# A Flamingo block of autocorrelation attention and mixture of experts: token numbers scattered by DMA, Newton's steps on GpSimd, three experts' weights converted during the attention

### What is the reference?

```python
corr = irfft(rfft(q) * conj(rfft(k)), n=L)            # autocorrelation attention
mean_value = corr.mean(axis=(1, 2))
_, index = top_k(mean_value.mean(axis=0), top_k)
tmp_corr = softmax(mean_value[:, index])
for i in range(top_k):
    agg = agg + take(v, (pos + index[i]) % L) * tmp_corr[:, i]
x = x + tanh(g_xattn) * (agg @ Wo.T + bo)              # q comes from layernorm(x), k and v from ctx

y = layernorm(x)                                       # feed-forward: 2 shared, 8 routed experts
raw = y @ centroids.T
top_idx = top_k(sigmoid(raw + routing_bias), 2)
top_w = softmax(sigmoid(raw)[top_idx])
shared = sum over 2 of gelu(y @ Wfc_sh.T) @ Wproj_sh.T
routed = sum over the 2 chosen of top_w * (gelu(y @ Wfc_r.T) @ Wproj_r.T)
x = x + tanh(g_ffn) * (y + shared + routed)
```

### What does the change do?

In both normalisations of batches 1 to 3, VectorE makes the statistics and the first guess of the inverse root; three Newton steps (four before) and the scaling go to GpSimd, where the second normalisation's store and residual follow. The one-hot matrices, by which a matmul turned slots into token numbers, are replaced by 32 indirect DMAs, which write each token's number to its slot in DRAM, and one load. The weights of three experts (one before) are converted by the end of the attention: a shared one, the other shared one and a routed one. The front takes both shared experts for batches 2 and 3, back to back, and the first one alone for batches 0 and 1; the second shared expert of batches 0 and 1 is left for the end. The combines are regrouped and begin with batch 2. The row of the lags' weights is skewed by a DMA that reads it from on-chip memory, without a copy in DRAM. The routing is cut into smaller pieces and begins at an earlier unit. Buffers move with it: the normalised rows into the fifth routed expert's region, part of the staging into the region of the transposed tokens.

```diff
+GROUPS = [((0, 0),), ((0, 1),), ((0, 2), (1, 2)), ((0, 3), (1, 3)), ((1, 0),), ((1, 1),)]
+UNITS = [(e, b, f) for group in GROUPS for e, b in group for f in range(KF)]
...
-WORDER = [0, 1, 2, 3, 4, NE + 1, 5, 6, 7, 8]
+WORDER = [0, NE + 1, 1, 2, 3, 4, 5, 6, 7, 8]
 PIECES_ALL = len(WORDER) * NPIECE
+FRONT = 3 * NPIECE
...
-PIECES = [0] * KF + [2] * (4 * KF) + [1] * KF
-assert sum(PIECES) == PIECES_ALL - NPIECE
+PIECES = [0] * 4 + [1] * 7 + [0] * 8 + [2] * 20 + [1] + [1] * 8
+assert len(PIECES) == UNITS_A and sum(PIECES) == PIECES_ALL - FRONT
+
+
+COMBINES = [0] * 3 + [3, 2] * 6 + [2]
+assert len(COMBINES) == UNITS_C and sum(COMBINES) == 2 * NT
...
+            for p in range(SHORT):
+                piece(p)
+            sp.wait_ge(s.ubias_done, 1)
...
+                for p in range(RING + 4 * b, RING + 4 * (b + 1)):
+                    piece(p)
 
             sp.wait_ge(s.crow_ready, 2)
-            sp.dma_start(crow_d[:, 0:SKEW - 1], crow[:, 0:SKEW - 1]).then_inc(s.crow_out, 16)
-            sp.wait_ge(s.crow_out, 16)
             for b in range(B):
-                cskew = bass.AP(crow_d.tensor, crow_d.offset + b * SKEW, [[1, P], [1, L]])
+                row = crow[b:b + 1, :]
+                cskew = bass.AP(row.tensor, row.offset, [row.ap[0], [1, P], [1, L]])
...
+            def newton(b, m):
+
+                t = slice(b * TB, (b + 1) * TB)
+                var, y, z = rstd[:, t, 0], rstd[:, t, 2], rstd[:, t, 3]
+                pool.wait_ge(s.rstd_req, m + 1)
+                for step in range(3):
+                    plink(pool.tensor_tensor(z, y, y, ALU.mult))
+                    plink(pool.tensor_tensor(z, z, var, ALU.mult))
+                    plink(pool.tensor_scalar(z, z, -0.5, 1.5, ALU.mult, ALU.add))
+                    plink(pool.tensor_tensor(y, y, z, ALU.mult))
+
+            def normalised(b):
+
+                newton(b, b - 1)
+                if b >= 2:
+                    pool.wait_ge(s.xnt_done, KD * (b - 1))
+                for n in range(b * TB, (b + 1) * TB):
+                    pool.tensor_scalar(xn[:, n % (2 * TB), :], xres[:, n, :], mv[:, n, 0:1], rstd[:, n, 2:3], ALU.subtract, ALU.mult).then_inc(s.xn_ready, 1)
...
+            def normalise(b):
+
+                newton(b, B + b - 2)
+                t = slice(b * TB, (b + 1) * TB)
+                plink(pool.tensor_tensor(rstd[:, t, 3], mv[:, t, 0], rstd[:, t, 2], ALU.mult))
+                plink(pool.tensor_scalar(rstd[:, t, 3], rstd[:, t, 3], -1.0, None, ALU.mult))
+                if b > 1:
+                    pool.wait_ge(s.xt_done, 2 * (b - 1))
+                    pool.wait_ge(yn_out[b % 2], 16 * (b // 2))
+                for n in range(b * TB, (b + 1) * TB):
+                    pool.tensor_scalar(yn[:, n % (2 * TB), :], xres[:, n, :], rstd[:, n, 2:3], rstd[:, n, 3:4], ALU.mult, ALU.add).then_inc(s.norm_ready, 1)
+                pool.wait_ge(s.norm_ready, b * TB)
+                store(b)
...
+            for b in range(1, B):
+                normalised(b)
+            pool.wait_ge(s.norm_lead, 2)
+            pool.wait_ge(s.norm_first, 2)
+            store(0)
+            normalise(1)
             residual(0)
-            pool.wait_ge(s.mix_done, 2 * B)
-            pool.iota(row_ramp, [[1, P]], base=0, channel_multiplier=0, allow_small_or_imprecise_dtypes=True)
-            pool.iota(chunk_ramp, [[1, CHUNKS]], base=0, channel_multiplier=0, allow_small_or_imprecise_dtypes=True)
-            pool.iota(token, [[P, NT]], base=1, channel_multiplier=1, allow_small_or_imprecise_dtypes=True).then_inc(s.ramps_ready, 1)
-            for b in range(1, B):
-                residual(b)
-
+            normalise(2)
+            residual(1)
+            normalise(3)
+            residual(2)
+            residual(3)
+
+
+            pool.wait_ge(s.tok_clear, 16)
+            pool.wait_ge(s.place_ready, 1)
+            for n in range(NT):
+                for k in range(2):
+                    pool.indirect_dma_start(tok_d, bass.IndirectOffsetOnAxis(place[:, n, k:k + 1], 0), tok[:, n:n + 1], None).then_inc(s.tok_out, 16)
+            pool.wait_ge(s.tok_out, 16 * 2 * NT)
+            pool.dma_start(gidx[:, :].bitcast(I32), tok_d.rearrange("(p a) o -> p (a o)", a=CHUNKS)).then_inc(s.tok_in, 16)
+            pool.wait_ge(s.tok_in, 16)
+            pool.wait_ge(s.table_ready, 1)
...
-            def inverse():
-
-                pe.wait_ge(s.hot_ready, 5)
-                for m in range(2 * NT):
-                    last = mm(ps[:, 7, 400:400 + CHUNKS], hot_row[:, m, :], hot_chunk[:, m, :], start=(m == 0), stop=(m == 2 * NT - 1))
-                last.then_inc(s.inv_done, 1)
...
             mixjob(1)
-            mixjob(2)
             xtpair(0, 0)
             xtpair(0, 1)
             for m in range(AHEAD):
                 up(m)
-            mixjob(3)
+            mixjob(2)
             for m in range(UNITS_A):
                 if m + AHEAD < UNITS_A:
                     up(m + AHEAD)
                 down(m)
-                if m in (1, 2):
-                    xtpair(1, m - 1)
-                if m in (5, 6):
-                    xtpair(2, m - 5)
-                if m in (8, 9):
-                    xtpair(3, m - 8)
-                if m == 11:
+                if m == 1:
+                    mixjob(3)
+                if m in (3, 5, 7):
+                    xtpair((m - 1) // 2, 0)
+                    xtpair((m - 1) // 2, 1)
+                if m == 9:
                     logits()
-                if m == 16:
+                if m == 13:
                     totals()
-                if m == 18:
+                if m == 14:
                     places()
-                if m == 25:
-                    inverse()
...
+            def rsqrt_guess(b, scale):
+
+                t = slice(b * TB, (b + 1) * TB)
+                var, y = rstd[:, t, 0], rstd[:, t, 2]
+                link(v.tensor_scalar(var, mv[:, t, 1], EPS, 1.0 / scale ** 2, ALU.add, ALU.mult))
+                return v.tensor_scalar(y.bitcast(I32), var.bitcast(I32), -0.5, float(RSQRT), ALU.mult, ALU.add)
+
             def rstds(b, scale):
 
                 t = slice(b * TB, (b + 1) * TB)
                 var, y, z = rstd[:, t, 0], rstd[:, t, 2], rstd[:, t, 3]
-                link(v.tensor_scalar(var, mv[:, t, 1], EPS, 1.0 / scale ** 2, ALU.add, ALU.mult))
-                link(v.tensor_scalar(y.bitcast(I32), var.bitcast(I32), -0.5, float(RSQRT), ALU.mult, ALU.add))
-                for step in range(4):
+                link(rsqrt_guess(b, scale))
+                for step in range(3):
...
+                    for p in range(4 * (b - 1), 4 * b):
+                        low(p)
...
-            for p in range(4):
-                low(p)
             uevac(2)
             uevac(3)
+            for p in range(16, FRONT):
+                low(p)
...
+            def norm2_first():
+                v.wait_ge(s.x2_ready, TB)
+                rows_stats(0)
+                rstds(0, SC)
+                t = slice(0, TB)
+                v.scalar_tensor_tensor(out=rstd[:, t, 3], in0=mv[:, t, 0], scalar=-1.0, in1=rstd[:, t, 2],
+                                       op0=ALU.mult, op1=ALU.mult).then_inc(s.norm_req, 1)
+                v.wait_ge(s.norm_req, 1)
+                for n in range(TB - 2):
+                    v.tensor_scalar(yn[:, n, :], xres[:, n, :], rstd[:, n, 2:3], rstd[:, n, 3:4], ALU.mult, ALU.add).then_inc(s.norm_lead, 1)
...
+                rsqrt_guess(b, SC).then_inc(s.rstd_req, 1)
...
+            def slot_places():
+
+                v.wait_ge(s.slots_ready, 2)
+                link(v.tensor_scalar(row_u[:, :, :], slots[:, :, :], P - 1, None, ALU.bitwise_and))
+                link(v.tensor_scalar(place[:, :, :], slots[:, :, :], 7, None, ALU.logical_shift_right))
+                v.scalar_tensor_tensor(out=place[:, :, :], in0=row_u[:, :, :], scalar=float(CHUNKS), in1=place[:, :, :],
+                                       op0=ALU.mult, op1=ALU.add).then_inc(s.place_ready, 1)
...
-            circulant(0)
-            circulant(1)
-            for p in range(4, NPIECE):
-                low(p)
+            for b in range(B):
+                circulant(b)
             mixed(0)
-            norm2(0)
-            circulant(2)
-            circulant(3)
-            mixed(1)
+            norm2_first()
             xtlow(0, 0)
             xtlow(0, 1)
-            mixed(2)
+            mixed(1)
             norm2(1)
-            split(0, 0)
-            split(0, 1)
-            mixed(3)
-            split(0, 2)
+            for m in range(AHEAD):
+                split(0, m)
             for m in range(UNITS_A):
-                if m % KF == KF - 1 and m < UNITS_A - 1:
+                if m in (4, 6, 8):
+                    xtlow(m // 2 - 1, 0)
+                    xtlow(m // 2 - 1, 1)
+                if m + AHEAD < UNITS_A:
                     split(0, m + AHEAD)
-                    if m < B * KF:
```

(224 more changed lines are left out.)

139 lines of the change are left out of this document (50 added, 89 removed).

### Where does the old version spend its time?

The page is one execution under the profiler, slowest core; times in us unless marked ns, Lnnn a source line. Parts: engine busy times, 40 slices in busy tenths (PEclk is TensorE's granted clock), DMA queues, the critical chain, the costliest instruction groups (busy, mean ns, idle before and its releaser), DMA issues.

```text
span 553.6 us, 10961 instructions
## 1 busy us (share of the span) xinstructions
PE 492.9 (89%) x3732; PEld 375.5 (68%) x3733; DVE 295.9 (53%) x705; ACT 268.1 (48%) x528; POOL 86.4 (16%) x121
## 2 busy tenths in 40 slices
PE   5897987886996928999899999999999998989994
PEld 4465664554664616566788988889899886866663
DVE  1988588874767898777532223222322232223574
ACT  0244241544774826686555445544555544445440
POOL 1000002142000000300311121112110101003773
PEclk9979998997998969899999999999999999899998
DMA  7802343021234335645201111111111111001444
GB/s 233 309 0 72 101 147 119 2 76 39 76 119 149 115 114 153 190 142 164 77 21 47 49 43 52 44 50 46 48 51 37 39 49 39 19 21 56 145 141 136
DMA packets 30700, 48.89 MB, mean 88 GB/s; under 512 B 4836, under 2 KB 15076, under 8 KB 30664
## 3 DMA queue, kind: packets, MB, share of 16 engines
q1 hardware_dynamic: 25016, 36.85, 20.4%
q0 software_dynamic: 3984, 11.41, 7.2%
q10 hardware_dynamic: 1664, 0.15, 0.2%
HBM read 37.77 MB, written 10.63 MB: 87 GB/s over the span
## 4 chain that ended last, share of the span: by engine, by line
PE 65%; DVE 22%; ACT 4%; issue 4%; DMA 2%; POOL 2%; POOLq 0%; SPq 0%; DVEq 0%; ACTq 0%
PE ps L706 20%; PE ps L723 19%; PE ps L622 9%; PE ps L641 8%; PE ps L512 3%; DVE hs L1156 2%; DVE wr L1088 2%; DVE xres L1296 2%; POOL rt L431 2%; DVE stats L986 2%; PE ps L656 2%; DVE xres L1135 1%; ACT hs L867 1%; DMA rt<-yslot_d,slots 1%; ACT ps L864 1%
## 5 line engine op out<-in xcount | busy, mean ns | idle before, releaser
L1156 DVE SCALAR_TENSOR_TENSOR hs<-ps,hs 128x512 f16<-128x512 f32 (+1 forms) x156 | 100.0, 642 | 204.6 <-ACT hs L867 204.4
L864 ACT ACTIVATE ps<-ps 128x512 f32<-128x512 f32 (+1 forms) x156 | 84.9, 544 | 119.7 <-PE ps L622 66.6
L706 PE MATMUL ps<-rt,wr 128*128 128x256 f16 (+1 forms) x1104 | 123.0, 259 | 6.6 <-DVE hs L1156 4.0
L867 ACT ACTIVATE hs<-ps 128x512 f16<-128x512 f32 (+1 forms) x156 | 87.2, 559 | 64.2 <-PE ps L723 62.1
L723 PE MATMUL ps<-wr,hs 128*128 x936 | 117.4, 274 | 0.0
L706 PEld LDWEIGHTS ps<-rt,wr 128*128 x1104 | 98.3, 98 | 22.4 <-issue 10.5
L723 PEld LDWEIGHTS ps<-wr,hs 128*128 128x128 f16 x936 | 89.5, 98 | 11.9
L421 POOL DMA_INDIRECT rt<-yn_d,gidx x39 | 38.6, 989 | 305.0 <-PE ps L656 210.4
L641 PE MATMUL ps<-wr,hs 128*128 128x256 f16 x384 | 51.4, 288 | 17.1 <-DVE xres L1296 16.5
L641 PEld LDWEIGHTS ps<-wr,hs 128*128 128x128 f16 x384 | 39.3, 103 | 31.8 <-DVE hs L1156 18.3
L622 PE MATMUL ps<-xt,wr 128*128 128x512 f16 x192 | 48.2, 390 | 7.4 <-DVE xt L1150 7.4
(11 more groups left out here) (221 smaller groups left out, 447.6 us busy)
## 6 DMA issues: line engine op xcount, KB each, us to landing
stage<-in_W SPq DMA_DIRECT2D x48, 256.0 KB, 3.0
ws<-in_W SPq DMA_DIRECT2D x20, 256.0 KB, 3.0
yslot_d<-stage SPq DMA_DIRECT2D x16, 256.0 KB, 2.1
wr<-in_W SPq DMA_DIRECT2D x12, 256.0 KB, 2.7
wr<-in_ctxT SPq DMA_DIRECT2D x4, 512.0 KB, 10.6
xres<-in_x SPq DMA_DIRECT2D x4, 512.0 KB, 10.2
yn_d<-ws POOLq DMA_DIRECT2D x4, 512.0 KB, 3.4
out_y<-xres SPq DMA_DIRECT2D x4, 512.0 KB, 3.2
```

What stands on the lines that cost most here:

```text
L706: last = mm(ps[:, n % RH, f * cols:(f + 1) * cols], wtile(w, a, k, (FU * g + f) * P, P), xst[:, j % RR, c, k, 0:cols], start=(m == 0), sto ...
L864: act.activation(ps[:, n % RH, 0:cols], ps[:, n % RH, 0:cols], ACT.Gelu, scale=1.0 / (SC * SC)).then_inc(s.g_ready, 1)
L867: act.activation(hs[:, n % RH, 0, 0:cols], ps[:, n % RH, 0:cols], ACT.Copy, scale=SC).then_inc(s.hi_done, 1)
L1156: v.scalar_tensor_tensor(out=hs[:, n % RH, 1, 0:cols], in0=ps[:, n % RH, 0:cols], scalar=SC, in1=hs[:, n % RH, 0, 0:cols], op0=ALU.mult, o ...
```

### How long did it take before?

| | |
|---|---|
| median of three runs | 555.84 us (555.14 to 556.02) |
| profiled execution | 555.4 us, span 553.6 us |
| PE busy | 492.9 us (89%) |
| VectorE (DVE) busy | 295.9 us (53%) |
| ScalarE (ACT) busy | 268.1 us (48%) |
| GpSimd (POOL) busy | 86.4 us (16%) |
| DMA | 48.89 MB, mean 88 GB/s |

### What happened to the run time?

Slower: a run takes 2.4% more time than it did.

The changed kernel takes 568.39 us (median of four runs, 567.11 to 570.54) against 555.49 us (553.8 to 556.02): a ratio of 1.0242, 95% interval 1.02 to 1.0283. It is slower, by 12.9 us. The forecast was 538 us.

A forecast was written before the change was run, and what follows sets the result against it. The prediction took TensorE to be short of input behind a busy VectorE, and the end to be set by GpSimd's gathers. It summed 555.8 - 5 (up to the first unit) - 12 (idle regained) to about 538 us, range 527 to 549.

The forecast's parts named there:

- slower outcome of about 560 us: Attention and front: GpSimd's Newton steps take twice as long or more and earlier weights delay the skewed band; slower, chance 0.08.
- TensorE is short of input in the front: Stretches 118 to 130 and 160 to 240 us: TensorE idles 25.3 us of 92, VectorE is busy; 12 us back.
- hold TensorE at the eighth unit: Front: Newton steps of three batches in a row on GpSimd hold up TensorE at about the eighth unit.
- 5 us gained up to the first unit: Before the front's first unit: 5 us gained, also because the third mixing product no longer stands ahead of it.
- GpSimd's Newton steps at 0.28 us: Normalisations on GpSimd: fourteen small operations at 0.28 us per batch, beside four at 0.55 us, about 6 us together.
- priced at 0.55 us: Normalisations on GpSimd: four operations per batch at 0.55 us each, beside the fourteen small ones.
- the 8 us forecast: Normalisation work moved to GpSimd: some 8 us per batch, with the waits between its operations.
- The scatters cost 40 us on GpSimd, well ahead of the first gather: Token-number writes on GpSimd: 32 times 0.96 us and gaps, some 40 us, well before the first gather needs them.
- The end stays set by 32 gathers, so the new order of the combines gives nothing: Last stage: 32 gathers on GpSimd set the end, so reordering the combines gains nothing.

### Why was the prediction wrong?

It forecast 538 us (its sum, 555.8 - 5 - 12, comes to 538.8), and 568.39 us was measured. The main cause is one line of the change for which the sum had no term: the four DMAs that skew the lags' row now read it from on-chip memory, each from a single partition. There 256 KB leave at 27 GB/s and take 9 to 10 us, and the four follow one another: the last circulant (the matrix, made from a skewed row, by which a batch's values are mixed) is made at 115.2 us, against 92 us in the kernel before, where it was not waited for. The first mix waits for the last circulant, since the change puts all four circulants ahead of it, and moves from 83.75 to 116.15 us. With the row back through DRAM and all else as changed the kernel took 543.45 us, 24.9 us less; with the direct read alone in the kernel before it took 575.52 us instead of 554.29 us; with four loads of the same size, also on-chip but with a partition for each row, the changed kernel took 541.25 us (one run, which mixes with other weights). That last run also took away the shift by 4 bytes from row to row, so the direct read is shown as the cause, and the single partition is its likely reason.

The Trainium skill states a limit that fits ("SBUF — State Buffer", section "Door 1: The DMA port swizzle"): each on-chip port that a transfer's partitions reach gives about 27.2 GB/s, and partitions 0 to 3 lie on one port. By that, an estimate, a load of 256 KB takes 9.6 us and the four take 39 us on one port. The trace agrees: 27 GB/s move through 30 us, and the circulants, which wait for the landings, start at 86.4, 96.2, 106.1 and 115.2 us. In the kernel the four rows lie in partitions 0 to 3. No run here tells one partition from one port.

The prediction did allow for a slower outcome of about 560 us, but by another mechanism, GpSimd's Newton steps at twice their price, and these cost no more than was priced. The kernel with the row through DRAM and two combines in every unit took 538.34 us, the figure of the forecast; that is luck, for there the front gave back more than the 12 us forecast and the stage ahead of it did not give the 5.

Point by point:

- "TensorE is short of input in the front": right, and the size was too small. Of 25.3 us idle, half (12 us) was to come back. From the first unit up to the first routed matmul the kernel before takes 173.4 us, the changed one 153.3 us. TensorE's waits from 100 to 275 us before sum to 29.2 us (16.9 + 7.4 + 2.4 + 1.3 + 0.6 + 0.6), in the same work after (127 to 282 us) to 8.8 us (2.6 + 1.6 + 1.3 + 1.0 + 0.9 + 0.6 + 0.5 + 0.3). The largest of each:

```profile
PE ps L641 <- DVE xres L1296: 16.9, 5, 11.0
PE ps L663 <- DVE rt L1267: 2.6, 1, 2.6
```

  In the kernel before 16.3 of these 16.9 us are two waits, which end at 171.5 and 205.8 us, for VectorE to add a block's result, which stands behind the routing, the one-hot matrices and low halves of weights in its order; between 183 and 205.8 us no Newton step is in that row. After, the same wait is 0.3 us. The wait for the transposed tokens, behind the Newton steps, falls from 7.4 to 1.6 us. So most of the gain goes with the routing and the weights and less with the Newton steps; no run separated the parts. The Newton steps on GpSimd did not hold TensorE at the eighth unit; what remains longest is 2.6 us for the routing's totals (how many tokens each expert has).
- "5 us gained up to the first unit": the step that failed. The sum counted VectorE's work and the mixing product, and neither named nor priced the skewed load, though the description of the change names it. It came out at +27.3 us. In three profiled executions without the direct read the first unit starts at 99.25, 101.39 and 104.06 us, against 100.23 us before: -1.0 to +3.8 us, not -5; what spreads them was not traced. So a second part of this step failed too: in all three, eight low halves of the added weights (4.81 us of VectorE) stand ahead of the first circulant, and TensorE waits 4.6 us for it. In the changed kernel the last band product ends 8.3 us earlier, at 50.7 us against 59.0 us, but the next stretch gives it back: four loads of weights stand ahead of the last band's store in the queue, which then takes 5.68 us (median 2.2 us before), and TensorE waits 3.8 us for the skewed band (2.8 to 4.0 us without the direct read). That the weights delay the store is read from the queue's order; no run moved them:

```profile
47.23 3.47 PE ps L565 x16
...
56.67 5.68 DMA band_d<-wr
62.37 2.75 DMA wr<-band_d
65.11 0.04 issue
65.16 1.05 PE ps L600 x2
```

  So the delay of the band by the weights, which the prediction had named as part of a slower outcome, was real as far as this shows, but only a few us.
- "GpSimd's Newton steps at 0.28 us": they took 0.22 to 0.25 us. The first normalisation's scaling, priced at 0.55 us from a multiply and add, took 1.34 us as a subtract and multiply. This scaling went with a TensorE wait of 4.8 us in the attention. The second batch's first normalisation held GpSimd for 8.3 us (18.46 to 26.76), near the 8 us forecast by luck: the scaling was priced too low and the small steps and waits too high.
- "The scatters cost 40 us on GpSimd, well ahead of the first gather": 32 of them at 1.13 us, with gaps, from 211.3 to about 257 us; the routed tiles did not start later for it.
- "The end stays set by 32 gathers, so the new order of the combines gives nothing": half right. The gathers still set the end, and for that reason the new order cost 3.2 us: the first combine (VectorE's addition of a gathered result) comes in the fourth unit, all eight gather buffers are full by then, and the ninth gather waits 3.53 us. With the row through DRAM and two combines in every unit the kernel took 538.34 us instead of 543.45 us, and its last stage was 3.9 us shorter.
- The 1.7 us after the issue of the last store: there SyncE waits for TensorE's instruction sequencer, 1.9 us, against 0.2 us before. It is 1.8 us in all three kernels that have the rest of the change without the direct read, and 0.2 us in the kernel before with the direct read alone, so it goes with the rest of the change; what it waits for was not traced.

```profile
SPq L69 <- PEq L69: 0.2, 1, 0.2
SPq L78 <- PEq L78: 1.9, 1, 1.9
```

The sum by stages: up to the first unit +27.3, the front -20.1, the routed tiles -0.2, the last stage +3.2 and what follows the last store +1.7, together 11.9 us, of 11.8 us between the spans.

### What carries over to other kernels?

Before a hop through DRAM is removed, look at how many partitions the new source has, and time it: a DMA that fans one partition's row out to 128 reads every byte from that partition, and here the detour (a small store and four loads, about 4 us each) was over 30 us quicker. Price every DMA whose addresses a change rewrites, also one that seems only to lose a step, and follow what stands behind it in program order. Where a ring of buffers is drained by another engine, the producer's lead is the ring's depth: start draining before the ring is full.

### What was unexpected of the hardware?

- 256 KB from one partition to 128, each row shifted by 4 bytes: 9 to 10 us each, at 27 GB/s and a DMA share of 0.89. The same bytes from 128 partitions landed in 2.5 us, and the overlapping pieces of one DRAM row in 3.7 and 4.1 us (medians of two kernels). Here the busy share of the DMA engines said nothing of the bytes that they moved.
- The slow loads also stalled the issuing queue: an issue took 9.78 us at most, against 0.34 to 0.43 us for the loads from DRAM, so that the weights behind them were issued from 92.4 us on, against 76.9 us before.
- On GpSimd a subtract and multiply of 128x256 f32 with two scalars per row took 1.34 us in the mean (1.22 us median), a multiply and add of the same shape 0.60 us. VectorE did four of the first kind in 1.38 us.
